# DLRM interaction and top layers on one core: a new order of all engines, and the tail of the network on VectorE

**Trace summary.** How to read it: one execution, slowest core, us unless ns; L and a number is a source line. 1 busy time by engine, 2 the same in 40 slices (tenths; PEclk the granted TensorE clock), 3 DMA queues, 4 the chain that set the end, 5 groups by cost and what they waited for, 6 DMA issues and landing times.

```text
span 183.4 us, 4404 instructions
## 1 busy us (share of the span) xinstructions
PE 151.0 (82%) x1693; PEld 105.0 (57%) x1693; DVE 101.1 (55%) x249; ACT 98.5 (54%) x262; POOL 99.8 (54%) x114
## 2 busy tenths in 40 slices
PE   0499979862699497759999999999969997878773
PEld 0295754550467365347578875768847454763372
DVE  0727932487258565733496893859768348620210
ACT  3323365874337547722595877558576656452422
POOL 4777778778778778777778778778710000000000
PEclk9999999999589789966999999999999999999999
DMA  4954355433111111111111111111100000000000
GB/s 102 238 145 133 94 143 99 127 84 88 23 27 32 27 26 32 25 25 29 26 27 34 27 29 29 27 26 32 24 16 0 4 2 2 4 4 0 0 0 4
DMA packets 8775, 8.32 MB, mean 45 GB/s; under 512 B 3889, under 2 KB 5809, under 8 KB 8754
## 3 DMA queue, kind: packets, MB, share of 16 engines
q0 software_dynamic: 3328, 3.41, 10.5%
q1 hardware_dynamic: 5426, 4.62, 9.0%
HBM read 8.02 MB, written 0.00 MB: 44 GB/s over the span
## 4 chain that ended last, share of the span: by engine, by line
POOL 53%; issue 19%; PE 16%; ACT 4%; DVE 4%; DMA 3%; POOLq 1%; ACTq 0%; DVEq 0%
POOL emb L280 53%; PE bank L442 5%; PE bank L479 3%; PE bank L469 2%; PE bank L384 1%; PE bank L400 1%; DMA emb<-in_table,idx 1%; DMA ids_raw<-in_ids 1%; PE bank L488 1%; ACT sq L638 1%; PE bank L413 1%; ACT z_t L680 1%; DVE z_stats L912 1%; POOLq L93 1%; DVE var_p L876 1%
## 5 line engine op out<-in xcount | busy, mean ns | idle before, releaser
L280 POOL DMA_INDIRECT emb<-in_table,idx x104 | 98.6, 948 | 33.1 <-issue 31.4
L400 PE MATMUL bank<-spr,proj_w 128*128 128x512 f32 x64 | 36.8, 659 | 0.2 <-DVE terms L895 0.2
L876 DVE TENSOR_REDUCE var_p<-sq 128x16 f32<-128x512 f32 x32 | 21.7, 679 | 12.9 <-ACT sq L638 12.8
L638 ACT ACTIVATE sq<-bank 128x512 f32<-128x512 f32 x32 | 19.3, 602 | 11.9 <-PE bank L400 11.7
L605 ACT COPY spr<-bank 64x512 f32<-64x512 f32 x32 | 18.5, 579 | 7.3 <-PE bank L384 6.9
L358 PE MATMUL bank<-con,emb 128*128 128x128 f32 x52 | 10.0, 311 | 14.9 <-DMA emb<-in_table,idx 14.9
L895 DVE TENSOR_TENSOR terms<-bank,rstd_p 128x512 f32<-128x512 f32 x32 | 21.6, 681 | 0.4
L369 PEld LDWEIGHTS bank<-gram,emb_t 128*128 128x128 f32 x104 | 15.3, 207 | 11.3 <-issue 6.4
L358 PEld LDWEIGHTS bank<-con,emb 128*128 128x128 f32 x52 | 6.9, 157 | 24.3 <-DMA emb<-in_table,idx 21.1
L384 PE MATMUL bank<-spread,emb_n 128*128 128x192 f32 (+4 forms) x128 | 20.5, 303 | 0.1
L442 PE MATMUL bank<-wl,feats_t 128*128 128x512 f32 x40 | 19.1, 597 | 1.1 <-ACT feats_t L671 0.6
(11 more groups left out here) (101 smaller groups left out, 179.7 us busy)
## 6 DMA issues: line engine op xcount, KB each, us to landing
emb<-in_table,idx POOLq DMA_INDIRECT x104, 2.5
w<-in_w_t SPq DMA_DIRECT2D x5, 256.0 KB
wl<-in_wl_t SPq DMA_DIRECT2D x5, 256.0 KB
dense_sb<-in_dense SPq DMA_DIRECT2D x4, 128.0 KB
w<-in_w_t SPq DMA_DIRECT2D x4, 128.0 KB, 2.1
wsi_raw<-in_wsi_rep SPq DMA_DIRECT2D x1, 208.0 KB, 2.7
con<-in_consts SPq DMA_DIRECT2D x1, 205.5 KB
con<-in_consts SPq DMA_DIRECT2D x1, 128.0 KB, 2.4
```

Of the source, the lines that this page charges most:

```text
L280: pool.indirect_dma_start(emb[:, t, i, h * D:(h + 1) * D], None, table, bass.IndirectOffsetOnAxis(ap=idx[:, at:at + 1], axis=0),).then_inc ...
L400: pe.matmul(proj_ps[n % 3][:], proj_w[:, h, :], spr[:, g % 2, h, :], start=True, stop=True)\
L638: act.activation(sq[:, h * BS:(h + 1) * BS, :], proj_ps[n % 3][:].rearrange("e (b p) -> e b p", p=PROJ), ACT.Square).then_inc(s_sq, 1)
L876: dve.tensor_reduce(var_p[:, a], sq[:, a, :], AX.X, ALU.add).then_inc(s_var_p, 1)
```

**Old kernel.**

| what | value |
|---|---|
| median of 3 runs | 185.12 us (185.12 to 185.38) |
| profiled execution | 185.24 us, span 183.4 us |
| busy: TensorE products | 151.0 us, 82% |
| busy: VectorE, ScalarE, GpSimd | 101.1, 98.5, 99.8 us (55%, 54%, 54%) |
| chain that ended last | GpSimd 53%, issue 19%, TensorE 16% |
| mean granted TensorE clock | 0.953 of full |

**Reference program.**

```python
def reference(...):                                        # batch 512, 26 tables of 64 columns
    e = stack([tbl_f[ids[:, f]] for f in range(26)], axis=1)           # [512, 26, 64]
    x = layer_norm(dense @ Wd.T, gd, bd)                               # [512, 128]
    y = layer_norm(einsum('bnd,ed->bne', e, Ws), gs, bs)
    y = layer_norm(einsum('bne,pn->bep', y, Wsi), gsi, bsi)            # [512, 128, 32]
    T = concatenate([x[:, None, :], swapaxes(y, 1, 2)], axis=1)        # [512, 33, 128]
    Z = einsum('bnd,bmd->bnm', T, T)[:, TRIL_I, TRIL_J]                # 528 pairs
    z = (layer_norm(Z @ Wl.T, gl, bl))  # columns from 384 on are masked to zero
    h = concatenate([z, dense], axis=1)
    h = maximum(h @ W_top1 + b_top1, 0)                                # 512 wide
    h = maximum(h @ W_top2 + b_top2, 0)                                # 256 wide
    return h @ W_top3                                                  # [512, 1]
```

**Modification.** The loop over steps becomes a loop over periods. In period p TensorE, ScalarE and VectorE work on the first half of block p (turn, gram, spread) and the second half of block p-1 (projections, terms, pairs); a tile's pairs, wide product, layers 1 and 2 follow in periods 5 to 8 behind the tile's first block. Two PSUM banks hold projections in place of three, and `hid_ps` is a bank of its own for layer 1 and the transposed features. The 528 pairs are packed in another way: three chunks are taken as they stand, and two are packed with 7 copies. The scaled weights `wl_g` are a tensor of their own. Layer 2 is computed with samples on the partitions; its bias is added on VectorE in tiles 0 to 2 and by a product issued ahead in tile 3, and ReLU, the product with `W_top3` and the sum are one VectorE instruction. The output is stored tile by tile, one value from each partition. The ids are laid out in another order, so that a tile's samples leave in the order of the batch.

```diff
-        proj_ps = banks[3:6]
+        proj_ps = banks[3:5]
+        wide_ps, hid_ps, pair_ps = banks[5:8]
...
-            sp.wait_ge(s_y, TILES)
-            sp.dma_start(out, y_row[:]).then_inc(s_out, 16)
-            sp.wait_ge(s_out, 16)
+            for t in range(TILES):
+                sp.wait_ge(s_y, t + 1)
+                sp.dma_start(out[:, t * P:(t + 1) * P].rearrange("o p -> p o"), y[:, t:t + 1]).then_inc(s_out, 16)
+            sp.wait_ge(s_out, 16 * TILES)
...
+            def layer2_bias(t):
+                pe.wait_ge(s_top, 16)
+                pe.wait_ge(s_z_n, t + 1)
+                pe.matmul(wide_ps[:, 0:H2], ones[0:1, :], top[0:1, 0, :], start=True, stop=False)
...
+                    last = pe.matmul(wide_ps[:, 0:H2], h1_t[:, k, :], w2[:, k, :], start=(k == 0 and t < TILES - 1),
+                                     stop=(k == H1 // P - 1))
...
-            for s in STEPS:
-                for t in tiles(s - 10):
+            for p in PERIODS:
+                for g in blocks(p):
+                    turn(g)
+                for g in blocks(p - 1):
+                    project(g, 0)
+                for g in blocks(p):
+                    gram_rows(g)
+                for t in tiles(p - 5):
+                    turn_feats(t, 0)
+                for t in tiles(p - 6):
+                    turn_feats(t, 1)
+                for t in tiles(p - 7):
                     turn_z(t)
-                for t in tiles(s - 8):
-                    turn_feats(t, 0)
-                for t in tiles(s - 12):
-                    layer3(t)
-                for t in tiles(s - 9):
-                    turn_feats(t, 1)
-                for g in blocks(s - 2):
+                for g in blocks(p - 1):
+                    project(g, 1)
+                if p == 0:
+                    turn_x()
+                    dense_layer1(0)
+                if p == 1:
+                    sum_x()
+                    dense_layer1(1)
+                if p == 2:
+                    aux_weights()
+                if p in (3, 4):
+                    dense_layer1(p - 1)
+                for t in tiles(p - 5):
+                    wide(t, (0, 1))
+                for t in tiles(p - 6):
+                    wide(t, (3, 4))
+                    if t == TILES - 1:
+                        keep_clock()
+                for t in tiles(p - 7):
+                    layer1(t, (0, 1))
+                for t in tiles(p - 8):
+                    if t == TILES - 1:
+                        layer2_bias(t)
+                    layer2(t)
+                for g in blocks(p):
                     spread_rows(g)
-                for t in tiles(s - 8):
-                    wide(t, 0)
-                for t in tiles(s - 9):
-                    wide(t, 1)
-                for g in blocks(s - 3):
-                    project(g, 1)
-                for t in tiles(s - 9):
-                    wide(t, 2)
-                for t in tiles(s - 10):
-                    layer1(t)
-                if s == 2:
-                    aux_weights()
-                for g in blocks(s):
-                    if g:
-                        turn(g)
-                for g in blocks(s - 4):
+                for t in tiles(p - 5):
+                    wide(t, (2,))
+                for t in tiles(p - 7):
+                    layer1(t, (2,))
+                for g in blocks(p - 1):
                     pair(g)
-                if s == 0:
-                    dense_layer1(2)
-                for t in tiles(s - 11):
-                    layer2(t)
-                for g in blocks(s - 2):
-                    project(g, 0)
-                for g in blocks(s):
-                    gram_rows(g)
...
+            def outputs(t):
+                dve.wait_ge(s_h2_ps, t + 1)
...
+                source = wide_ps[:, 0:H2]
+                if t < TILES - 1:
+                    dve.tensor_tensor(h2[:], source, top[:, 0, :], ALU.add).then_inc(s_h2, 1)
+                    dve.wait_ge(s_h2, t + 1)
+                    source = h2[:]
+                dve.scalar_tensor_tensor(h2_w[:], source, 0.0, top[:, 1, :], ALU.max, ALU.mult,
+                                         accum_out=y[:, t:t + 1]).then_inc(s_y, 1)
+
+            for p in PERIODS:
+                for t in tiles(p - 7):
+                    z_scales(t)
+                for t in tiles(p - 5):
+                    turn_pairs(t, 0)
+                    turn_pairs(t, 1)
+                for g in blocks(p - 1):
+                    proj_variances(g, 0)
+                for g in blocks(p):
+                    row_products(g)
+                    row_variances(g)
+                for g in blocks(p - 1):
+                    proj_variances(g, 1)
+                for g in blocks(p):
+                    normalise_rows(g)
+                for g in blocks(p - 1):
+                    proj_rstd(g)
+                    normalise_proj(g, 0)
                     normalise_proj(g, 1)
+                if p == 0:
+                    pair_weights()
+                if p == 3:
+                    sum_weights()
+                for t in tiles(p - 6):
                     z_variances(t)
+                for t in tiles(p - 7):
                     add_dense(t)
+                for t in tiles(p - 8):
+                    outputs(t)
...
```

More of the change, by code:

```diff
@@ L66, in pair_chunks, with rect @@
 def pair_chunks():
[L68 to L74, removed]
+    def rect(r0, r1, c0, c1):
+        return [(r, c) for r in range(r0, r1) for c in range(c0, c1)]
+    neighbours = [(y + 2, y + 1) for y in range(10, 32, 2)]
+    rest = rect(20, 24, 22, 30) + rect(20, 32, 30, 32) + rect(12, 16, 14, 18) + rect(24, 28, 26, 30)
+    for y in range(10, 30, 4):
+        rest += rect(y + 2, y + 4, y + 2, y + 4)
+    packed = [rect(12, 20, 18, 32) + neighbours, rest]
+    return [rect(0, 4, 0, 32), rect(4, 8, 0, 32), rect(8, 12, 0, 32)] + [x + [None] * (P - len(x)) for x in packed]
 def columns(widths):
@@ L354, in turn @@
                 pe.wait_ge(s_rows[g], 16 * HALVES * len(new_gathers(j)))
-                pe.wait_ge(*reader["turn_ps"])
-                reader["turn_ps"] = (s_emb_t, g + 1)
+                if g:
+                    pe.wait_ge(s_emb_t, g)
+                if j == 0 and t >= 2:
+                    pe.wait_ge(s_z_t, ZK * (t - 1))
                 for n, i in enumerate(new_gathers(j)):
@@ L421, in turn_feats @@
                     pe.wait_ge(s_feats, 2 * t + 1)
+                    if t == 0:
+                        pe.wait_ge(s_hd, H1 // P)
+                    else:
+                        pe.wait_ge(s_h1_sum, H1 // P * t)
+                    chunks = [feats[:, n * P:(n + 1) * P] for n in range(3)]
                 else:
                     pe.wait_ge(s_packed, t + 1)
-                pe.wait_ge(*reader["turn_ps"])
-                reader["turn_ps"] = (s_ft, 2 * t + part + 1)
-                parts = ([feats[:, PROJ + n * P:PROJ + (n + 1) * P] for n in range(2)], [packed[:, n, :] for n in range(3)])
@@ L427, in turn_feats @@
-                for n, chunk in enumerate(parts[part]):
-                    last = pe.transpose(turn_ps[:, n * P:(n + 1) * P], chunk, ident)
-                last.then_inc(s_ft_ps, 1)
[L431 to L450, removed]
+                    pe.wait_ge(s_ft, 2 * t + 1)
@@ new lines, in turn_feats, with wide @@
+                    chunks = [packed[:, t, n, :] for n in range(2)]
+                for n, chunk in enumerate(chunks):
+                    last = pe.transpose(hid_ps[:, n * P:(n + 1) * P], chunk, ident)
+                last.then_inc(s_ft_ps, 1)
+            def wide(t, chunks):
+                for k in chunks:
+                    pe.wait_ge(s_ft, 2 * t + k // 3 + 1)
+                    if k == 0:
+                        if t == 0:
+                            pe.wait_ge(s_wl_g, CHUNKS)
+                            pe.wait_ge(s_wl_aux, len(SUM_CHUNKS))
+                        else:
+                            pe.wait_ge(s_y, t)
+                    last = pe.matmul(wide_ps[:], feats_t[:, k, :], wl_g[:, k, :], start=(k == 0), stop=(k == CHUNKS - 1))
+                    if k == CHUNKS - 1:
+                        last.then_inc(s_wide, 1)
@@ L452, in turn_z, with keep_clock @@
+            def keep_clock():
+                pe.wait_ge(s_prod, BLOCKS_ALL)
+                for _ in range(CLOCK_PRODUCTS):
+                    pe.matmul(gram_ps[:], ident, wl[:, 0, :], start=True, stop=True)
             def turn_z(t):
                 pe.wait_ge(s_z_n, t + 1)
-                pe.wait_ge(*reader["turn_ps"])
-                reader["turn_ps"] = (s_z_t, ZK * (t + 1))
+                pe.wait_ge(s_emb_t, min(BLOCKS * (t + 2), BLOCKS_ALL))
                 for k in range(ZK):
@@ L458, in turn_z, with layer1 @@
                 last.then_inc(s_zt_ps, 1)
-            def layer1(t):
-                if t == 0:
+            def layer1(t, part):
+                if t == 0 and 0 in part:
                     pe.wait_ge(s_w1z, 16 * ZK)
```

(192 more changed lines are left out.)

270 lines of the change are left out of this document (104 added, 166 removed).

**Effect.** Change in run time: +0.86%.

The changed kernel takes 187.44 us (186.04 to 188.9, four runs) against 185.16 us before; the ratio is 1.0086, 95% interval 1.0053 to 1.0119, so it is 0.9% slower; its slowest run, 188.9 us, lay in a slower state and is not in the ratio. 174.5 us were forecast. The profiled execution took 186.04 us with a span of 184.2 us, 0.8 us more than the 183.4 us before. The runs of the changed kernel differ by about 2 us even without that one, more than those of the kernel before. So the medians tell a cause only to about a microsecond, and a profile, exact to a tenth, is one execution out of that spread.

The account below looks back on a forecast made before the run. Gathers were taken to bound the kernel until 135 us, the leftover work after that. Savings of 10 to 11, 2 and 1 us, together 13 to 14, less 3 us given back, led to 174.5 us, range 167 to 184 us.

Parts of the forecast that it names:

- the late start of the last block: At the last block's turn: a late start from the loop's pace is not made up, giving back 3 us.
- the saving between the last pairs and the statistics: From last pairs to statistics of z, 10.4 us before: fewer packing copies and transposed chunks save about 2 us.
- the VectorE pass that replaces layer 3: After the statistics, 13 us before: one pass for ReLU, product and sum saves about 1 us.
- the loop of one block: With two blocks in flight, one block through all engines: 7.7 us, 8.1 to 8.5 with the tile's work.
- the gathers' 8.1 us: GpSimd's gathers for one block, issued back to back and left alone by the change: 8.1 us per block.
- The blocks' own tail: From the last block's turn to its pairs, 25 us before: about 14 us, saving 10 to 11 us.
- The other side: Each block needs 9.2 us, the last begins at about 152 us, kernel 187 us; chance of slower 0.15.

Follow-up runs that it names:

- a third kernel with rows: The changed kernel with one-row stores and three fill products ahead of tile 3's wide products; 178.25 us, ratio 0.960 to the kernel before.

**Why the prediction was wrong.**

The forecast was 10.6 us less; the profiled span grew by 0.8 us. Of these 11.4 us the store makes 6.3 us, for which the sum had no term; the late start of the last block 3.1 us beyond the 3 us that were charged; and the saving between the last pairs and the statistics that did not come 2 us. Two smaller deviations of 0.6 and 0.7 us nearly cancel.

**The main cause is the store of the output.** The change replaced one store of a row of 512 values by four stores of one 4-byte value from each of 128 partitions, and the last of them is waited for at the very end. It took 7.8 us from its issue to the end of the span, the row 1.5 us: 6.3 us, more than the kernel lost. With rows of 128 values stored instead (products of layer 3 in place of its sums), and nothing else touched but a wait that guards their buffer, the kernel took 179.3 us and not 187.4 us; with the column store put into the kernel before, that one went from 185.4 to 190.8 us. The prediction went term by term through the end of the kernel and had no term for the store: it priced the VectorE pass that replaces layer 3 (about 1 us saved; 1.7 us measured) and stopped there. The Trainium skill, "DMA: Bandwidth & Descriptors", section "Latency and other measured facts", speaks of a fixed cost of about 2 us for a DMA. Here the span ended 1.4 to 1.5 us after the issue of a row, somewhat less than that, and 7.8 us after the issue of the column, far more.

**The stores also slow the gathers, but what this costs the loop stays open.** Near the store of tile 0 a gather took 5.46 us to land and not the median 2.5 us; in two kernels with less tile work, the median landing beside that store was 5.1 us with columns and 2.4 us with rows. TensorE rarely waited for it. In one pair of profiles the last block was turned 1.4 us earlier with rows, in another 0.9 us; but a third kernel with rows needed as long for its last seven blocks as the changed kernel (59.5 us). In the medians rows gave 8.1 us, 7.8 us with less tile work, and 6.2 us with the fill products that are told below. So 6.3 us at the end are shown, and between nothing and 1.8 us more.

**The forecast of a gain holds without that store, at half its size.** With rows the kernel took 179.3 us, 5.8 us less than before and not 10.6 us. That kernel stores values that are not the output; what it would cost to bring the sums into a row was not measured.

**The last block began 6.1 us late, not 3 us.** The prediction said that the loop of one block would take 8.1 to 8.5 us and give back 3 us. It took 8.47 us in the mean from the fifth block to the last (48.02 to 141.15 us, eleven blocks). The loop was sized right, at the upper end; the mistake was to charge only 3 us for it: 8.5 us against the gathers' 8.1 us is 6 us over fifteen blocks by the prediction's own numbers. In the kernel before, where both of these blocks had waited for their rows, the same eleven steps took 7.97 us each (47.46 to 135.09 us). Eleven times 0.50 us and the 0.56 us by which the fifth block was late make the 6.1 us. The mean hides where it comes from: a block beside layer 1 took 9.1 us (72.59 to 81.67), the one before it 7.8 us. Without a fifth of the wide products (the third of five) and a third of layer 1 in the first three tiles the last turn came 1.9 to 2.4 us earlier. Where the rest arises is not shown: with that work left out and rows stored as well, the last turn was still 2.8 us later than in the kernel before, and the loop differs by 1.3 us from one execution to another.

**The blocks' own tail got shorter as forecast.** From the turn of the last block to its pairs 10 to 11 us were to be saved, since the old order had two unfinished blocks and layer work in TensorE's queue there; the new one has one block and less of that work. It was 24.95 us and is 15.0 us: 9.9 us saved.

**From the pairs to the statistics of z nothing was saved, where 2 us were forecast.** The shorter work is there, but it was paid back by TensorE's clock. With fewer blocks in flight TensorE stood idle for 3.8 of the 9.3 us ahead of the wide products (busy 4.21 of 6.2 us and 1.29 of 3.1 us); then its granted clock averaged 0.67, part of the time at 1.2 GHz instead of 2.4 GHz, and three wide products took 4.5 us instead of 2.8 us. With three products of no use to the result in the waits the clock stayed full, the stretch took 8.7 us and not 10.4 us, and the kernel 184.5 us. The Trainium skill, "TensorE: Matmul & The Clock Gate", Part 1, says that the gate is set by how busy the engine has been of late; the traces with and without the fill agree.

**The other side was named with the wrong mechanism.** The prediction's way to a slower kernel was a loop of 9.2 us per block, for 187 us. The kernel took 187.4 us with a loop of 8.47 us, by a term at the end that the list did not have; that the two times agree is luck.

**What to carry to other kernels.**

When a change moves where a result lies (partitions instead of a row), cost its store as a term of its own, above all if it is the last thing waited for; then look at what else uses the DMA engines at that moment. A shorter pipeline gives back time at the end and takes it in the steady state, where each tenth of a microsecond over the pace of the source is multiplied by the number of blocks. And idle stretches that an order opens on TensorE can cost the next products their clock, so that a saving ahead of them may be paid back in full.

**What was not expected of the hardware.**

A store of 512 bytes as 128 values of 4 bytes from 128 partitions took 7.4 to 8.3 us to land in four transfers of the changed kernel. The changed kernel moved 9492 packets and the one with row stores 8924, 142 more for each column; whether the number of pieces or of partitions makes the time was not tested. The store of tile 0 raised the DMA engines' share of an 8 us window from 0.15 to 0.61 while it ran, with a gather beside it taking 5.46 us. In the kernel before, TensorE's granted clock averaged 0.83 to 0.88 in stretches of 20 us from 30 to 90 us, where it waited for rows up to 5 us at a time; in the changed kernel, with its waits short, it was 1.0 there, and fell only in the tail.
